# Moving one normalisation from VectorE to GpSimd, and routing weights and a division one half step sooner

### What does this kernel compute?

```python
h = _layernorm(x) * (1 + ca) + sa
x = x + ga * attention(h)                       # 16 heads, softmax over 256 keys
h = _layernorm(x) * (1 + cb) + sb
scores = softmax(h @ gate_w.T)
idx = top_k(scores + gate_b, 2)[1]
cw = sum(one_hot(idx, E) * scores[idx], axis=1)  # routing weights, tokens x 8
h1 = einsum('td,efd->etf', h, w1) + b1
h3 = einsum('td,efd->etf', h, w3) + b3
y = einsum('etf,edf->etd', swiglu(h1 * h3), w2) + b2
x = x + gb * (einsum('te,etd->td', cw, y) + shared(h))
```

### What does the change do?

Chunk 2 is no longer normalised by VectorE in slot 3 of the last body; GpSimd does it with its own `normalise2`, behind its Newton steps and ahead of its three splits. The transposes of the routing weights of chunks 0 and 1 and their copies on ScalarE go from half step 2 to half step 1, and the transposes of the last batch's attention output and its division go from half step 4 to half step 3.

```diff
-    X2T_AT, H2_AT, XN2_AT = (0, 1, 8), (1, 2, 8), 3
+    X2T_AT, H2_AT = (0, 1, 8), (1, 2, 8)
...
-    CWT_BY, CWT_OUT_BY = (2, 2, 17, 50), (2, 2, 17, 50)
-    OT_BY, DIV_BY, CT_BY, CT_OUT_BY = 4, 4, 10, 10
+    CWT_BY, CWT_OUT_BY = (1, 1, 17, 50), (1, 1, 17, 50)
+    OT_BY, DIV_BY, CT_BY, CT_OUT_BY = 3, 3, 10, 10
...
             def normalise2(c):
                 if c == 0:
                     pool.wait_ge(stage_ready, 4 * NB)
+                if c == 2:
+                    pool.wait_ge(x2T_done, 1)
                 for k in range(CT):
...
                 elif at(b, NB - 1):
                     for n in range(3):
                         newton(1, n)
+                    normalise2(2)
                     for c in range(EARLY):
                         split_h2(c)
...
-            def normalise2(c):
-                dve.wait_ge(newton2, 24)
-                dve.wait_ge(xn2_ready, c)
-                dve.wait_ge(x2T_done, c - 1)
-                for k in range(CT):
-                    t = c * CT + k
-                    last = dve.tensor_scalar(xn2[c % 2][:, k * P:(k + 1) * P], xs[:, t, :], mv2[:, t, 0:1],
-                                             rstd2[:, t:t + 1], ALU.subtract, ALU.mult)
-                last.then_inc(xn2_mid, 1)
...
-                    if last and i == XN2_AT:
-                        normalise2(2)
...
             def normed2T(c):
-                if c < 2:
+                if c < EARLY:
                     pe.wait_ge(xn2_ready, c + 1)
...
                 if c == 2:
-                    pe.wait_ge(xn2_mid, 1)
                     pe.wait_ge(hf2_ready, 1)
```

More of the change, by code:

```diff
@@ L253, in block_kernel @@
         xn2_ready = sem("xn2_ready")
-        xn2_mid = sem("xn2_mid")
         xn2_late = sem("xn2_late")
```

### What did one profiled run look like?

How to read it: one execution, slowest core, us unless ns; L and a number is a source line. 1 busy time by engine, 2 the same in 40 slices (tenths; PEclk the granted TensorE clock), 3 DMA queues, 4 the chain that set the end, 5 groups by cost and what they waited for, 6 DMA issues and landing times.

```text
span 344.3 us, 6310 instructions
## 1 busy us (share of the span) xinstructions
PE 308.5 (90%) x1884; PEld 223.2 (65%) x1884; DVE 287.0 (83%) x566; ACT 215.2 (62%) x403; POOL 203.0 (59%) x291
## 2 busy tenths in 40 slices
PE   1696999989999999989989889999999997999973
PEld 1655766777677776757767657776767664776731
DVE  6789786888888888897858489999889999999981
ACT  4636787887878888767655624555475844564531
POOL 2175557574747567588540267648975754757760
PEclk9969999999999999999999989999999999999995
DMA  6810000100000000000000222123222112132300
GB/s 199 304 51 5 3 4 20 47 2 5 4 0 5 2 2 2 2 4 4 5 0 2 94 67 76 34 72 59 63 65 92 49 44 82 44 61 84 100 0 30
DMA packets 9435, 15.39 MB, mean 45 GB/s; under 512 B 3096, under 2 KB 3616, under 8 KB 9280
## 3 DMA queue, kind: packets, MB, share of 16 engines
q1 hardware_dynamic: 9264, 14.80, 14.2%
q10 hardware_dynamic: 144, 0.26, 0.3%
HBM read 13.67 MB, written 1.12 MB: 43 GB/s over the span
## 4 chain that ended last, share of the span: by engine, by line
PE 54%; DVE 21%; issue 9%; POOL 7%; ACT 5%; DMA 3%; POOLq 1%; ACTq 0%; DVEq 0%
PE bank L1261 9%; PE bank L1167 8%; PE bank L1233 7%; PE bank L1169 7%; PE bank L1168 7%; DVE M L875 5%; PE bank L1445 5%; PE bank L1245 5%; POOL F L537 3%; POOL F L546 2%; DVE F L1139 2%; DVE F L1091 2%; DVE F L1099 2%; ACT F L625 1%; PE bank L1293 1%
## 5 line engine op out<-in xcount | busy, mean ns | idle before, releaser
L875 DVE TENSOR_REDUCE M<-bank 128x2 f32<-128x512 f32 x128 | 85.8, 683 | 20.0 <-PE bank L1233 19.6
L625 ACT ACTIVATE F<-bank 128x512 f32<-128x512 f32 x128 | 73.5, 599 | 11.5 <-PE bank L1245 9.7
L546 POOL TENSOR_TENSOR F<-F 128x512 f32<-128x512 f32 x35 | 45.9, 1312 | 56.1 <-DVE F L1139 44.1
L1233 PE MATMUL bank<-Kx,Qst 128*128 128x512 f32 x128 | 59.8, 470 | 7.0 <-DVE M L875 6.4
L741 ACT ACTIVATE F<-bank,b 128x512 f32<-128x512 f32 x36 | 24.8, 689 | 56.1 <-PE bank L1169 56.1
L1245 PE MATMUL bank<-Qst,Kx 128*128 128x256 f32 x256 | 51.9, 285 | 0.1
L1245 PEld LDWEIGHTS bank<-Qst,Kx 128*128 128x128 f32 x256 | 46.9, 189 | 5.9 <-ACT F L625 0.8
L537 POOL TENSOR_TENSOR F<-F,cwB 128x512 f32<-128x512 f32 x32 | 46.2, 1444 | 4.3 <-DMA cwB<-cw_scratch 4.3
L459 POOL TENSOR_SCALAR Kx<-stage,cols 128x256 fp32r<-128x256 f32 x96 | 45.3, 490 | 0.0
L1445 PE MATMUL bank<-F,w 128*128 128x512 f32 x72 | 39.2, 629 | 3.3 <-DVE F L1158 1.8
L456 POOL TENSOR_TENSOR Qst<-stage,zcol 128x256 fp32r<-128x256 f32 x24 | 14.7, 613 | 44.3 <-DVE stage L858 44.3
(11 more groups left out here) (145 smaller groups left out, 626.3 us busy)
## 6 DMA issues: line engine op xcount, KB each, us to landing
cwB<-cw_scratch SPq DMA_DIRECT2D x32, 256.0 KB, 3.3
F<-in_w SPq DMA_DIRECT2D x1, 2304.0 KB, 11.4
Qst<-mhl SPq DMA_DIRECT2D x64, 4.0 KB
out_y<-ga_b SPq DMA_DIRECT2D x4, 256.0 KB, 3.5
xs<-in_x SPq DMA_DIRECT2D x3, 256.0 KB, 5.6
w<-in_w SPq DMA_DIRECT2D x1, 576.0 KB, 12.3
ga_b<-ga_scratch SPq DMA_DIRECT2D x1, 512.0 KB, 4.6
xs<-in_x ACTq DMA_DIRECT2D x1, 256.0 KB, 3.8
```

The lines of the kernel that those rows point to most:

```text
L546: pool.tensor_tensor(av[r], X[r], sg[r], ALU.mult).then_inc(a_ready, 1)
L625: act.activation(pt[i % PE_RING], bank[ST_BANK + i % 2][:], ACT.Exp, scale=SCALE)\
L875: dve.tensor_reduce(out=M[:, par, i % 2, 2 * (i // 2):2 * (i // 2) + 2], in_=bank[S_BANK + i % 2][:].rearrange("p (a k) -> p a k", a=2), a ...
L1233: pe.matmul(bank[S_BANK + i % 2][:], Qst[par][:, g, qt * P:(qt + 1) * P], Kx[:, par, 2 * pair:2 * pair + 2, :].rearrange("p a b -> p (a b) ...
```

### How long did it take before?

| | before |
|---|---|
| time, median of 3 | 346.18 us (346.01 to 347.26) |
| the profiled execution's own time, and its span | 346.15 us, 344.3 us |
| PE busy | 308.5 us, 90% |
| DVE busy | 287.0 us, 83% |
| ACT busy, POOL busy | 215.2 us, 203.0 us |
| the chain that ended last | PE 54%, DVE 21%, issue 9%, POOL 7%, ACT 5%, DMA 3% |
| last slots of attention, 170 to 175 us | PE busy 3.62 of 5.00, DVE 3.84 |
| early chunk 0, 192 to 203 us | PE busy 8.42 of 11.00, DVE 7.56, granted clock 0.85 |
| the next 30 us, 203 to 233 us | PE busy 30.00, DVE 28.33, granted clock 0.99 to 1.00 |
| longest wait of DVE L1139 for POOL L537 | 3.2 us |

### What happened to the run time?

New time over old: 0.9854, so faster.

The changed kernel takes 341.57 us (median of 4, 341.3 to 342.21) against 346.61 us for the kernel before beside it (median of 4, 346.01 to 347.26). The ratio is 0.9854, with a 95% interval from 0.9825 to 0.9884: 5.0 us, or 1.5%, faster. The profiled execution took 342.21 us, the longest of the four, with a span of 340.4 us.

What follows compares the result with a forecast made beforehand. TensorE stands idle in two places where the chain of waits runs through other engines. Attention body 0.7 plus chunk 0 3.0 make 3.7 us, taken as 3.6: 342.6 us, range 341.0 to 344.9.

Steps and rivals of the forecast that it cites:

- the last attention body: Last attention body: TensorE's 1.38 us wait for the division goes, but it waits about 0.7 us for scaled chunk 2; net 0.7 us.
- chunk 0: Early chunk 0: routing weights leave about 3.2 us sooner, VectorE's 3.2 us and TensorE's 2.58 us waits go; gain 3.0 us.
- perhaps a little more: After chunk 0's stall: unsized extra gain if the clock's dip to 0.85 goes with the idle time.
- The division's place: Chunk 0: division now ahead of VectorE's 3.2 us wait for GpSimd's product; that wait and TensorE's 2.58 us wait go.
- The way to a slower kernel: Ahead of all experts: later splits delay the routing weights, TensorE stalls, 3.1 us lost, about 348 us; chance of slower 0.06.

### Why was the prediction right, and where it was not?

The prediction was 342.6 us, in a range from 341.0 to 344.9; measured were 341.57 us. It summed 0.7 us from the last attention body and 3.0 us from chunk 0, took 3.6 us, and the gain was 5.0 us (4.0 to 6.1 by the interval; 3.9 us between the two profiled spans). Of the 1.4 us between forecast and median gain, 0.4 us is the kernel before itself, which took 346.18 us when the forecast was made and 346.61 us beside the changed kernel.

**The main cause.** ScalarE works in program order, and in the kernel before the copies of the routing weights stood behind its first sigmoid and the table load ahead of it (1.28 + 0.64 us). So the weights started on their way through DRAM only 7.55 us after the first expert matmul. GpSimd waited 4.28 us for them, VectorE 3.2 us for GpSimd's product, and TensorE 2.58 us for the division that VectorE had behind it. With the copies one half step sooner they start 3.7 us after the first expert matmul instead of 7.0 (3.3 us sooner, forecast 3.2), the write is issued after 4.28 us and all three waits are gone. Moving the weights' transposes and copies alone made chunk 0 (from the first expert matmul to VectorE's residual of the last batch, 32.7 us before) shorter by 3.6 us of the 3.8 that the whole change gives (343.41 us against 347.58 us beside it); putting back the copies alone in the changed kernel lost 3.5 us of it in a trace of its longest execution, and 2.9 of 5.1 us by the ratios of the runs to the kernel before beside them; and moving TensorE's transposes without the copies gave nothing and cost 0.4% (348.7 us against 347.17 us beside it). The Trainium skill, in ScalarE: Activation LUTs, section What ACT_TABLE_LOAD costs, puts the load at about 1283 ns, and the trace agrees with 1.28 us. It adds about 1380 ns of drain for each switch of set; in this trace 0.02 us lie between the activation ahead and the load, and 0.01 us between the load and the sigmoid, so here the measured 1.28 us is the price.

**Attention body, forecast 0.7 us, measured 0.9.** The steps held one by one. With the normalisation on GpSimd VectorE divides 2.7 us sooner, as forecast (4.44 us after the variances of batch 6 instead of 7.18 us), and TensorE's wait of 1.38 us is gone; GpSimd takes 3.14 us (forecast 3.1); its late first split then holds back the scaling of chunk 2, and TensorE waits 0.49 us for that where 0.7 was forecast. That leaves 0.9 us. With this part alone the distance to the first expert matmul fell by 0.93 us. Only the traces show this share: by the ratios the weights and the division moved without the normalisation gain 5.2 us (3.5 to 6.9), and the whole change 5.1 us (4.0 to 6.1).

**Chunk 0, forecast 3.0 us, measured 3.8.** This is the term that was mis-sized. VectorE's second product of expert 2, which frees TensorE's banks, starts 15.8 us after the first expert matmul before and 12.5 us after: 3.3 us, close to the 3 us forecast for it. The other 0.5 us lies between that product and VectorE's residual of the last batch, 16.95 us before and 16.42 us after, and it goes with the clock, which the prediction left at "perhaps a little more". Before, TensorE restarted from its wait of 2.58 us with a granted clock of 0.85 over 192 to 203 us: from the start of its second layer to the fourth matmul of the next half step it took 4.33 us, against 2.71 us after, where the clock is 1.00. Of these 1.6 us only some 0.5 counted, since VectorE was busy for most of that time; two of its waits, 0.77 us at 204.93 us and 0.24 us at 212.40 us, are gone. The other kernels bear this out: where TensorE did not run at the lower level between that product and the residual, VectorE took 16.4 to 16.6 us from one to the other (the weights moved alone, the division alone, both, or the changed kernel with ScalarE's copies put back), and where it did, behind waits of 3.10 and 2.75 us, 18.05 us (the normalisation alone) and 18.44 us (TensorE's transposes alone). The Trainium skill, in TensorE: Matmul & The Clock Gate, Part 1, has two levels, 1.2 and 2.4 GHz, with 426.7 and 215.7 ns from start to start of 512-column matmuls; the chain of the trace agrees on the levels with 0.43 and 0.23 us.

**The division's place, a step that was wrong in its weight.** The prediction said that the division now stands ahead of VectorE's wait for GpSimd's product, and that so this wait and TensorE's wait for the division go. With the weights alone moved, and the division where it was, both waits went too; in the traces the division's move adds 0.3 us to that. Where the weights are late it is worth more, as work that fills the gap: moved alone it took TensorE's wait of 2.58 us away and made chunk 0 shorter by 1.8 us. By the ratio it gained 3.9 us (344.74 us against 347.58 us in the median; 2.4 to 5.4), which the interval of the weights alone (2.5 to 6.5) overlaps, so that it is the smaller cure is shown by the traces only.

**The way to a slower kernel, about 348 us,** was that the later splits make the routing weights late and TensorE stalls on their transposes ahead of all experts. It did not come about: the weights were ready on VectorE at 184.6 us (184.35 + 0.26), and TensorE took their transposes at 185.32 us, right behind half step 1.

**What stays open.** The medians differ by 5.0 us and the two traces by 3.9: the execution traced before is 0.46 us under its median, and the one after is 0.64 us over it, the longest of its four. The stages sum to 4.7 us (0.9 + 3.8); the trace after has a later fall of the clock (0.94 between 283 and 303 us) that the trace before has not. Executions of the kernel before ranged from 346.17 to 349.74 us beside one set of runs, longer where their mean granted clock was lower, so single microseconds between medians can't be told apart from this spread. With the normalisation alone the median gained 2.4 us where its trace, of the longest of its seven executions, shows 0.9 in the part it touches, and no run says where the rest is from.

### What carries over to other kernels?

When an engine works in order, look at what its queue puts ahead of a small copy that a long way (a DMA through DRAM, another engine, a third) hangs on: here about 2 us of sigmoid and table load ahead of 1.05 us of copies set off waits on three engines. Move producer and consumer together: the transposes moved alone only pushed the copies back, and the kernel took 348.7 us against 347.17. Two cures of the same stall don't add: read which wait each would remove, and price the second on the kernel that already has the first.

### What did the hardware show that was not expected?

TensorE's clock after a wait. In the kernel with only the normalisation moved TensorE waited 3.10 us, and its next rows are these (granted clock 0.80 over 192 to 203 us and 0.88 over 203 to 213):

```profile
201.78 2.08 PE L1434 MATMUL bank<-F,w 128*128 128x512 f32 x2
202.87 1.42 PE L1157 MATMUL bank<-stage,w13h 128*128 128x512 f32 x1
204.08 0.63 PE L1158 MATMUL bank<-stage,w13l 128*128 128x512 f32 x1
```

The same rows after the change take 1.12, 0.79 and 0.39 us. Matmuls at the lower level followed waits of 2.40 us (copies put back), 2.58 (before), 2.75 (transposes alone) and 3.10 us; none followed the wait of 1.50 us in the run with the division alone, nor the one of 1.04 us in the run with the transposes alone. But the length of the wait doesn't settle it. Later, at the same place of all eight traces, TensorE waits 1.90 to 1.92 us for VectorE. In the changed kernel the lower level follows:

```profile
281.67 0.50 PE L1157 MATMUL bank<-Kx,w13h 128*128 128x512 f32 x1 [1.91 <-DVE F L1081]
...
282.80 0.63 PE L1157 MATMUL bank<-Kx,w13h 128*128 128x512 f32 x1
```

The granted clock is 0.66 in the 5 us from 282 us on, and also 0.66 in the 5 us from 283 us on with the weights and the division moved but not the normalisation. In the other six, the kernel before among them, it is 1.00 in the 5 us behind this wait. No run says what decides it.

From the start of the second layer to the fourth matmul of the half step behind it, the lower level cost 1.6 us after the wait of 2.58 us and 2.4 us after those of 2.75 and 3.10 (5.15 us each time, against 2.71). So a stall of TensorE was paid for once more after it had ended. VectorE, busy for most of that time, hid part of it: up to the residual 0.5 of the 1.6 us and 1.6 to 2.0 of the 2.4 us were left.
